# A four-layer graph network on eight cores: nodes interleaved by pairs, layer 0 and row sums moved forward, more zero matmuls, layer 3 weights applied after its aggregation

### What is the reference?

```python
h = max(_layernorm(x), 0);  x = x + L0(h, adj)   # small GCN on nodes 0..24, five groups, fused by a softmax
h = max(_layernorm(x), 0);  x = x + L1(h, adj)
h = max(_layernorm(x), 0);  x = x + L2(h, adj)
h = max(_layernorm(x), 0);  x = x + L3(h, adj)

# L1
agg = epsilon * x + einsum('bnm,bmd->bnd', adjacency, x)
h = silu(_rmsnorm(einsum('bnd,dh->bnh', agg, W1) + b1, rms_weight))
out = einsum('bnh,hd->bnd', h, W2) + b2

# L2
xn = (x - mu) * rsqrt(var + LN_EPS) * gamma + beta
s_out, s_in = rsqrt(sum(adj, axis=1)), rsqrt(sum(adj, axis=2))   # 0 where the sum is 0
L = eye - s_out[:, :, None] * adj * s_in[:, None, :]
pre = xn @ W_self + einsum('bij,bjf->bif', L, xn) @ W_neigh
out = softplus(pre)

# L3
d = power(sum(adj_matrix, axis=-1), -0.5)                         # 0 where infinite
norm_adj = adj_matrix * d[:, :, None] * d[:, None, :]
transformed = einsum('bnf,of->bno', node_features, W) + b
out = relu(einsum('bnm,bmo->bno', norm_adj, transformed))
```

### Which lines change?

- Input: epsilon is loaded as one element and spread over the partitions by a matmul, where it was loaded once for each partition. Loads of `x` (from pair 1 on) and stores put two neighbouring nodes on one partition, so that a piece is 1 KB where it was 512 B; the adjacency's rows, the copies of sums and the epsilon terms follow that order. Tile 0 of the adjacency is loaded after `w1` and `b1`, and gamma, beta and b3 are loaded apart and later.
- Layer 0: its gather and first matmuls come before the first adjacency tile on TensorE, and VectorE takes its relu earlier.
- Layer 1: four tiles are split where three were; the low part of tile 7 is made later. `b1` is prepared by ScalarE and GpSimd in place of VectorE. The aggregate is copied and split pair by pair. Row sums are added up and taken on TensorE earlier.
- Zero matmuls: their counts and places change (6, 9, 3, then 3, 4, and 3 in each of two blocks, and 2 ahead of layer 3).
- Layer 2: gamma and beta are folded into the weights. The last feature of the normalised block is replaced by ones, so that a weight row carries beta; one VectorE operation for each block goes away, and the neighbour product gets a 129th column that gives the row sum for layer 3's bias.
- Layer 3: the transposes and the product with `w3` ahead of the aggregation go away, and the product with `w3` replaces the transposes behind it. ScalarE makes the high part straight from the relu with the scale. GpSimd makes `x2` plus the scaled bias, and the output is `max(sum * s_in + that, x2)`.

```diff
...
-SPLIT = [3, 4, 5]
-LOWS = [3, 4, 5, 6, 7, 0, 1, 2]
+SPLIT = [3, 4, 5, 6]
+HIGHS = [3, 4, 5, 6, 7, 0, 1, 2]
...
+        def nodes_of(ap, k):
+            if k < 2:
+                return blk(ap, k)
+            return two(ap, k // 2).rearrange("p (n i) -> p n i", i=2)[:, :, k % 2]
+        def in_pairs(ap, q):
+            if q == 0:
+                return ap.rearrange("p (i n) -> p i n", i=2)
+            return ap.rearrange("p (n i) -> p i n", i=2)
+        def agg_pair(ap, q):
...
             def tile(j):
-                sp_.dma_start(raw[:, j, :], t_in["adjT"][j * P:(j + 1) * P, :]).then_inc(adj_in[j], 16)
...
+                rows_of = t_in["adjT"][j * P:(j + 1) * P, :]
+                if j >= 2:
+                    rows_of = t_in["adjT"][j // 2 * PAIR:(j // 2 + 1) * PAIR, :].rearrange("(p i) n -> p i n", i=2)[:, j % 2, :]
+                sp_.dma_start(raw[:, j, :], rows_of).then_inc(adj_in[j], 16)
...
-            nodes(EARLY, x_in)
+            nodes(1, x_in)
+            node_pairs(1, 1, x_in)
             sp_.dma_start(w0[:, 0:G0 * E0], t_in["w10"]).then_inc(w10_in, 16)
...
-            nodes(LATE, x_late_in)
+            node_pairs(2, 2, x_late_in)
...
-            for j in (3, 4, 5, 6, 7, 0):
+            nodes(0, x_first_in)
...
             sp_.dma_start(w1[:, :], t_in["L1_gnn_W1"]).then_inc(w1_in, 16)
-            sp_.dma_start(b1in[:, :], t_in["L1_gnn_b1"].partition_broadcast(2)).then_inc(w1_in, 16)
...
+            for row in (0, LOROW):
+                sp_.dma_start(b1in[row:row + 1, :], t_in["L1_gnn_b1"].partition_broadcast(1)).then_inc(w1_in, 16)
+            tile(0)
+            sp_.dma_start(rows[:, 0:HID + D], t_in["rows"][0:HID + D].partition_broadcast(P)).then_inc(w_in, 16)
             sp_.dma_start(weights[:, :], t_in["weights"]).then_inc(w_in, 16)
...
-                sp_.dma_start(out[q * PAIR:(q + 1) * PAIR, :].rearrange("(k p) d -> p k d", p=P),
-                              by_block(two(o, q))).then_inc(stored, 16)
+                rows_of = out[q * PAIR:(q + 1) * PAIR, :]
+                if q == 0:
+                    sp_.dma_start(rows_of.rearrange("(k p) d -> p k d", p=P), by_block(two(o, q))).then_inc(stored, 16)
+                else:
+                    sp_.dma_start(rows_of.rearrange("(p i) d -> p (i d)", i=2), two(o, q)).then_inc(stored, 16)
...
+            def spread_eps():
+                pe.wait_ge(eps_in, 16)
+                pe.wait_ge(ones_ready, 1)
+                mm(hid[0][:, HALF - 1:], ones[0:1, :], eps1[:, :], start=True, stop=True).then_inc(eps_mm, 1)
...
-                    pe.wait_ge(w_ready, 2)
+                    pe.wait_ge(w_ready, 1)
+                    pe.wait_ge(b1_done, 2)
...
-                    last = mm(acc2[1][:, k:k + 1], blk(rowsum, k), ones[:, 0:1], start=True, stop=True)
+                    last = mm(acc2[1][:, k:k + 1], nodes_of(rowsum, k), ones[:, 0:1], start=True, stop=True)
...
+            def turn_gamma_beta():
+                pe.wait_ge(l2_in, 16)
+                for i in range(2):
+                    last = mm(acc2[0][:, i:i + 1], gb_row[:, i * D:(i + 1) * D], ones[0:1, 0:1], start=True, stop=True)
...
+            def idle_bank():
+                pe.wait_ge(agg_lo, 2)
+                keep_busy(acc1[0], 3)
+            def fold_weights():
+                pe.wait_ge(fold_done, 1)
+                mm(acc2[1][:, P:P + D], fold[:, :], wneigh, start=True, stop=True)
+                mm(acc2[1][:, P + D:P + 2 * D], fold[:, :], wneigh, start=True, stop=False)
+                mm(acc2[1][:, P + D:P + 2 * D], fold[:, :], wself, start=False, stop=True).then_inc(fold_mm, 1)
...
-                    last = mm(blk(pair_bank[q], 2 + i), blk(nbT, 2 * q + i), wneigh, start=True, stop=True)
+                    last = mm(pair_bank[q][:, i * PQ:(i + 1) * PQ], blk(nbT, 2 * q + i), wn[:, :], start=True, stop=True)
...
-            def output_turn(q):
+            def output_weights(q):
                 pe.wait_ge(oT_copied, q + 1)
                 for i in range(2):
-                    last = nc.tensor.transpose(blk(out_bank[q], i), blk(oT, 2 * q + i), ident[:, :])
+                    last = mm(blk(out_bank[q], i), blk(oT, 2 * q + i), w3, start=True, stop=True)
...
-            keep_busy(turn, 7)
+            keep_busy(turn, 6)
+            spread_eps()
             layer0_degrees()
-            keep_busy(turn, 8)
+            keep_busy(turn, 9)
+            layer0_gather()
+            keep_busy(turn, 3)
             layer0_biases()
-            layer0_gather()
+            layer0_hidden()
             a1_tile(1)
-            layer0_hidden()
             pe.wait_ge(eps_ready, 1)
...
             for k in LATE:
                 eps_tile(k)
             layer0_spread()
-            for j in SPLIT:
-                a1_split(j)
-            a1_tile(6)
+            a1_split(3)
             a1_tile(7)
+            a1_split(4)
+            a1_split(5)
+            a1_split(6)
             eps_tile(0)
             a1_tile(0)
-            keep_busy(turn, 4)
+            keep_busy(turn, 3)
...
-            keep_busy(turn, 6)
+            turn_gamma_beta()
+            row_sums()
+            keep_busy(turn, 4)
             for s in range(1, NB):
                 hidden_turn(s - 1)
...
                     a2_tile(0, s - 4)
                     xn_turn(s - 4)
...
+                    idle_bank()
                 if s == NB - 1:
+                    pe.wait_ge(ws_done, 1)
                     a2_tile(1, 0)
                 second(s - 1)
                 if s == 1:
-                    row_sums()
...
             self_part(3)
             for j in (4, 5, 6, 7):
                 a2_tile(1, j)
-            turn3(0)
+            pe.wait_ge(xnT_copied, 3)
+            keep_busy(acc1[0], 2)
             neighbour_part(2)
-            transform3(0)
             neighbour_part(3)
-            turn3(1)
-            transform3(1)
...
             a3_half(2)
-            turn3(2)
             a3_pair(2, 2)
             a3_pair(3, 2)
-            transform3(2)
             a3_half(3)
-            turn3(3)
             a3_pair(2, 3)
             a3_pair(3, 3)
-            transform3(3)
...
                 a3_pair(2, j)
-            output_turn(0)
-            output_turn(1)
+            output_weights(0)
+            output_weights(1)
             a3_pair(3, 5)
-            output_turn(2)
+            output_weights(2)
             a3_pair(3, 6)
             a3_pair(3, 7)
-            output_turn(3)
+            output_weights(3)
...
-            act.dma_start(eps[:, :], t_in["L1_gnn_epsilon"].partition_broadcast(P)).then_inc(small_in, 16)
+            act.dma_start(eps1[:, :], t_in["L1_gnn_epsilon"].partition_broadcast(1)).then_inc(eps_in, 16)
...
             def v3_high(q):
-                act.wait_ge(v3_done, q + 1)
-                a(two(v3H, q), two(v3, q), ACT.Copy).then_inc(v3_hi, 1)
...
+                act.wait_ge(rd_done, q + 1)
+                act.wait_ge(r3_done, q + 1)
+                for k in (2 * q, 2 * q + 1):
+                    last = a(blk(v3H, k), blk(r3, k), ACT.Copy, scale=rd3[:, k:k + 1])
+                last.then_inc(v3_hi, 1)
...
+            a(h1H[:, SPLIT[0] * D:(SPLIT[-1] + 1) * D], h1[:, SPLIT[0] * D:(SPLIT[-1] + 1) * D], ACT.Copy).then_inc(h1_hi, 1)
+            for j in SPLIT:
                 split_hi(j)
-            for k in SPLIT:
-                act.wait_ge(h1_done, k)
-                a(blk(h1H, k), blk(h1, k), ACT.Copy).then_inc(h1_hi, 1)
-            for j in (3, 4, 5, 6, 7):
-                split_hi(j)
+            act.wait_ge(w1_in, 48)
...
+            a(b1R[0:1, :], b1in[0:1, :], ACT.Copy).then_inc(b1_done, 1)
+            a(b1hi[LOROW:, :], b1in[LOROW:, :], ACT.Copy).then_inc(w1_hi, 1)
+            split_hi(7)
             act.wait_ge(ln1_shift, 3)
             relu1(0)
-            split_hi(0)
-            act.wait_ge(w1_in, 32)
-            a(w1H[:, :], w1[:, :], ACT.Copy).then_inc(w1_hi, 1)
-            a(b1hi[:, :], b1in[:, :], ACT.Copy).then_inc(w1_hi, 1)
-            for g in range(2):
-                act.wait_ge(a1_mm, g + 1)
-                a(half(aggH, g), acc1[g][:, :], ACT.Copy).then_inc(agg_hi, 1)
+            for j in (0, 1, 2):
+                split_hi(j)
+            for q in range(NQ):
+                if q % 2 == 0:
+                    act.wait_ge(a1_mm, q // 2 + 1)
+                else:
+                    act.wait_ge(agg_lo, q)
+                a(agg_pair(aggH, q), in_pairs(two(acc1[q // 2], q % 2), q), ACT.Copy).then_inc(agg_hi, 1)
...
-            relu3(0)
             nb_copy(2)
             nb_copy(3)
-            r3T_copy(0)
+            relu3(0)
+            v3_high(0)
             relu3(1)
+            v3_high(1)
             softplus_abs(2)
-            r3T_copy(1)
-            v3_high(0)
             softplus_exp(2)
             softplus_log(2)
             softplus_abs(3)
...
+            dve.wait_ge(l0_c1, 1)
```

(149 more changed lines are left out.)

155 lines of the change are left out of this document (76 added, 79 removed).

### Where does the old version spend its time?

How to read it: one execution, slowest core, us unless ns; L and a number is a source line. 1 busy time by engine, 2 the same in 40 slices (tenths; PEclk the granted TensorE clock), 3 DMA queues, 4 the chain that set the end, 5 groups by cost and what they waited for, 6 DMA issues and landing times.

```text
span 107.3 us, 1547 instructions; the slowest of 8 cores (100.8 to 107.3 us)
## 1 busy us (share of the span) xinstructions
PE 91.9 (86%) x477; PEld 70.3 (66%) x477; DVE 75.1 (70%) x251; ACT 52.6 (49%) x122; POOL 28.3 (26%) x43
## 2 busy tenths in 40 slices
PE   4995199999999995997868699999979978999960
PEld 3661047987578443766666399977858667898940
DVE  4406307070969889999799999999773989833071
ACT  3330400998700292472436567676634988651330
POOL 0042003000000500299680455523450070430000
PEclk9999855556999999999999999999999999999999
DMA  2369999999410000000000000000000000000023
GB/s 58 85 217 307 352 340 338 315 334 246 159 62 0 0 0 0 0 0 0 0 3 0 0 6 0 3 0 0 0 0 6 0 0 0 0 0 6 0 82 113
DMA packets 4379, 8.13 MB, mean 76 GB/s; under 512 B 498, under 2 KB 2674, under 8 KB 4372
## 3 DMA queue, kind: packets, MB, share of 16 engines
q1 hardware_dynamic: 4084, 7.97, 23.2%
q10 hardware_dynamic: 288, 0.07, 0.3%
HBM read 7.52 MB, written 0.52 MB: 75 GB/s over the span
## 4 chain that ended last, share of the span: by engine, by line
PE 47%; DVE 23%; DMA 10%; issue 7%; ACT 6%; POOL 2%; SPq 1%; DVEq 0%
DMA raw<-in_adjT 10%; PE acc L236 5%; PE acc L229 5%; PE acc L226 5%; PE acc L227 5%; PE mlp L336 5%; PE hid L279 4%; DVE rowsum L702 3%; PE turn L289 3%; DVE adjL L691 3%; DVE xn L872 2%; PE acc L251 2%; DVE u L889 2%; POOL rs L1047 2%; PE acc L317 2%
## 5 line engine op out<-in xcount | busy, mean ns | idle before, releaser
L226 PE MATMUL acc<-adjH,v2H 128*128 128x512 f32 (+1 forms) x46 | 17.7, 384 | 0.6 <-ACT v2H L529 0.5
L229 PE MATMUL acc<-adjH,v2L 128*128 128x512 f32 (+1 forms) x46 | 16.4, 356 | 0.4 <-DVE v2L L876 0.4
L1047 POOL TENSOR_TENSOR rs<-ve,power 128x2 f32<-128x2 f32 (+3 forms) x7 | 6.5, 935 | 37.2 <-DVE ve L716 26.0
L227 PE MATMUL acc<-adjL,v2H 128*128 128x512 f32 (+1 forms) x46 | 16.3, 353 | 0.0
L236 PE MATMUL acc<-raw,h 128*128 128x512 f32 x20 | 11.2, 699 | 2.3 <-DMA raw<-in_adjT 2.3
L523 ACT ACTIVATE h<-x,sh,rs 128x128 f32<-128x128 f32 x8 | 3.4, 483 | 19.1 <-DVE sh L723 19.1
L336 PE MATMUL mlp<-weights,sT 128*128 128x128 f32 x64 | 8.8, 281 | 1.9 <-DVE x L911 1.9
L336 PEld LDWEIGHTS mlp<-weights,sT 128*128 128x128 f32 x64 | 7.8, 191 | 3.8 <-issue 1.8
L226 PEld LDWEIGHTS acc<-adjH,v2H 128*128 128x128 f32 x46 | 8.7, 189 | 2.3 <-ACT v2H L529 1.2
L222 PE MATMUL turn<-still 128*128 128x512 f32 x25 | 8.9, 503 | 1.5 <-DVE still L731 1.5
L229 PEld LDWEIGHTS acc<-adjH,v2L 128*128 128x128 f32 x46 | 8.7, 188 | 2.1 <-DVE v2L L876 0.8
(11 more groups left out here) (186 smaller groups left out, 200.0 us busy)
## 6 DMA issues: line engine op xcount, KB each, us to landing
raw<-in_adjT SPq DMA_DIRECT2D x8, 512.0 KB, 14.1
w<-in_w SPq DMA_DIRECT2D x2, 640.0 KB, 11.1
rows<-in_rows SPq DMA_DIRECT2D x1, 512.0 KB, 11.4
out<-w SPq DMA_DIRECT2D x4, 128.0 KB, 1.9
weights<-in_weights SPq DMA_DIRECT2D x1, 448.0 KB, 15.7
x<-in_x SPq DMA_DIRECT2D x1, 256.0 KB, 13.3
w<-in_L_gnn_W SPq DMA_DIRECT2D x1, 256.0 KB
x<-in_x SPq DMA_DIRECT2D x1, 192.0 KB, 7.4
```

What stands on the lines that cost most here:

```text
L226: mm(dst, sH, mH, start=start, stop=False)
L227: mm(dst, sH, mL, start=False, stop=False)
L229: return mm(dst, sL, mH, start=False, stop=stop)
L1047: return gp.tensor_tensor(dst, src, power[0:dst.shape[0], 0:n], ALU.pow)
```

### How fast was the old version?

| what | before |
|---|---|
| time, median of 3 runs (lowest to highest) | 108.67 us (108.27 to 108.84) |
| the profiled execution's own time | 109.28 us |
| its span on the slowest core (core 1) | 107.3 us |
| spans of the eight cores | 100.8 to 107.3 us |
| mean granted TensorE clock of the eight cores | 0.932 to 0.983 of full speed; core 1: 0.936 |
| TensorE matmul busy on core 1 | 91.9 us (86%) |
| VectorE busy | 75.1 us (70%) |
| ScalarE busy | 52.6 us (49%) |
| GpSimd busy | 28.3 us (26%) |
| moved by DMA | 8.13 MB in 4379 packets, nearly all of it before 33 us |

### What was expected?

TensorE was taken to bound the kernel from 13 us on, VectorE close behind between 40 and 75 us. Terms summed to 8.9 us, less 1.5 us for moved chains: 108.7 - 7.4 = 101.3 us, range 97.5 to 105.3 us.

### What happened to the run time?

Slower: a run takes 4.1% more time than it did.

The change made the kernel slower: 113.16 us in the median (112.65 to 113.24) against 108.67 us (108.27 to 108.84), a ratio of 1.041 with a 95% interval of 1.037 to 1.045. The profiled execution took 113.11 us; its slowest core (core 3) has a span of 111.3 us, the other cores 105.0 to 111.3 us.

A forecast was written before the change was run, and what follows sets the result against it.

The forecast's parts named there:

- Step 1: Front, 10 to 30 us: layer 0's first matmuls and zeros fill TensorE's wait; half of 6.8 us back, 3.4 us.
- Step 2: Middle of layer 1: row sums (1.96 us of TensorE) and additions move earlier, some VectorE work returns; 1.5 us won.
- Step 3: After layer 1's aggregation: VectorE's b1R item (0.73 us) leaves the chain; with the pairwise split, 1 us won.
- Step 4: Layer 2: eight VectorE items of 0.26 us go away, 2.1 us, partly hidden; 0.8 us won.
- Step 5: Layer 3: 1.7 us won at aggregation's start, 1 us from two rounds leaving TensorE's stream, 0.5 us back at output.
- The rival: Clock still drops; strided pair copies, VectorE folding, GpSimd bias work lengthen chains; gains cancel, 109.5 us; slower: 0.08.

The follow-up runs named there:

- run 27: Not a follow-up run: the words "with the broken run" mean the first run of zeros broken by epsilon's matmul; 27 of 32 counts slow cores.

### Why was the prediction wrong?

**Outcome.** Faster by 7.4 us was forecast, and the kernel became 4.5 us slower. Two placements of work are the main cause: a one-column matmul inside the first run of zero matmuls, and the row sums with their additions ahead of layer 1's first turn (the transposing of a block). With epsilon's one-element matmul moved behind the second run of zeros the kernel took 110.55 us (-2.6 us). With the rest of TensorE's first stream put back as well it took 109.73 us; this further 0.8 us is not clear, as the executions of the two overlap (110.25 to 112.33 and 108.15 to 110.7 us). With the row sums and their additions also put back it took 107.72 us (a further -2.0 us), 1.2 us below the kernel before on the same chip. Measured against the kernel before, the loss lies in the middle of the slowest core: from the first hidden product to the last copy of a turned (transposed) block it went from 28.4 to 33.25 us, +4.9 us, while all other stages together gained 0.7 us. The front lost nothing against the kernel before; there a gain that the change could have brought was thrown away.

**Step 1, the clock in the front (forecast: 3.4 us back; measured: nothing on the slowest core).** The idle time before the first adjacency tile was filled as thought, but the forecast assumed that TensorE would enter it at full speed. The changed stream breaks the first run of zeros after six, with a matmul of one column that holds TensorE for 0.51 us (4.32 to 4.83 us), and seven of eight cores then ran the next nine zeros at 0.47 us each, against 0.26 us with that matmul moved. On the slowest core the half speed lasted to about 24 us, and layer 0's first matmuls took 4.39 us, as long as at the low clock before (4.10 us). Layer 0's reduction (its last step, into `x`) began at 32.81 us, against 32.74 us. With TensorE's old stream put back (109.73 us) it began at 29.27 us on the slowest core of the trace, 3.5 us sooner than in either kernel, so the rest of the new front was a gain. The run that shows the cause moved the one-column matmul and put a seventh zero in its place; whether six zeros alone would have done the same was not tried. The pattern repeats: in four traces with the broken run 27 of 32 cores are slow in the next zeros, in four with seven zeros in a row the next eight take 2.1 to 3.3 us on all 32. The half speed up to 24 us is the worst form of it, and not needed for a time near 113 us: in the execution of 112.65 us no core has the mean clock of 0.96 that goes with it. Why the matmul matters is not measured; the Trainium skill says (TensorE: Matmul & The Clock Gate, Part 1: The HAM clock gate) that the default state is throttled and activity releases the throttle, and the traces agree as far as the first zeros take 0.48 to 0.49 us each in both kernels and later ones 0.26 us.

The size of the term was also too large from the start: it charged the low clock to 10 us of a window in which TensorE was busy for only 7.29 us. Over busy time the loss is 0.37 x 7.29 + 0.31 x 10 = 5.8 us, not 6.8 us.

**The clock column misled.** The changed kernel's slowest core has a granted clock of 1.00 from 10 to 24 us and a mean of 0.962; the kernel before has 0.59 in the same window and a mean of 0.936. Yet four float32 matmuls of 512 columns take 3.76 us in that stretch and 1.99 us later at 26.8 us. The column also reads 1.00 from 0 to 5 us on every core of both kernels, where the first zeros take 0.48 to 0.49 us each. The same page of the Trainium skill warns under "Seeing it yourself" that the clock events of a profile have been seen to be unreliable; here the durations disagree with them by a factor of 1.9. Later the column and the durations agree. Windows of the changed kernel and then of the kernel before, around the row sums (columns: us; busy us of PE, PEld, DVE, ACT, POOL; clock; DMA share, GB/s):

```profile
46.00:49.00 3.00, 0.76 (x4) 0.76 (x4) 2.97 (x4) 0.81 (x3) 2.79 (x4) 0.88 0.00 0
49.00:55.00 6.00, 6.00 (x24) 5.41 (x24) 3.54 (x11) 0.98 (x2) 2.06 (x2) 0.50 0.00 0
```

```profile
46.00:49.00 3.00, 2.86 (x18) 2.03 (x16) 2.96 (x4) 2.22 (x5) 2.92 (x3) 1.00 0.00 0
49.00:55.00 6.00, 3.81 (x28) 3.32 (x29) 5.10 (x12) 1.90 (x4) 4.62 (x5) 1.00 0.01 1
```

**Step 2, the row sums and additions (forecast: 1.5 us won; measured: the middle they stand in took 4.9 us longer, and 3.0 us of it came back with them).** This is the step that turned the sign. The forecast counted the matmuls that leave the loop and not what they stand in front of. VectorE now adds two adjacency tiles into the row sums (2.48 us) before it weighs the first two blocks (multiplies them by the norm's weights), TensorE waits 2.28 us for the sum with nothing to do, where six zeros filled the gap before, the granted clock is 0.50 (1.2 GHz) from 49 to 55 us, and at that speed the 16 row-sum matmuls take 3.57 us (1.95 us before), four zeros 1.92 us and the turn 0.85 us. The first turned block is copied 10.52 us after the first hidden product, against 3.51 us. The loop gives 2.1 us back.

```profile
48.24 3.57 PE L366 MATMUL acc<-ones,rowsum 128*128 128x1 f32 x16 [2.28 <-DVE rowsum L750]
51.67 2.05 PE L261 MATMUL turn<-still 128*128 128x512 f32 x4
```

Putting both back won 3.0 us of the 4.9 us in this stretch (30.26 us). No run isolates the other 1.9 us, but the trace of the changed kernel has a wait of 1.84 us in the loop that belongs to neither: TensorE needs the low part of layer 2's first block, and VectorE first makes the low part of tile 7, which the change moved to this place, and copies the folded weights. There the kernel before waited 0.50 and 0.40 us, and with both put back 0.95 us are left, besides 0.82 us for the folding operands.

```profile
66.97 0.50 PE L268 MATMUL acc<-adjH,v2L 128*128 128x512 f32 x1 [1.84 <-DVE v2L L913]
```

```profile
64.88 1.19 DVE L739 TENSOR_TENSOR adjL<-raw,adjH 128x1024 fp32r<-128x1024 f32 x1
...
66.19 0.27 DVE L967 TENSOR_SCALAR wn<-acc 128x128 f32<-128x128 f32 x1
66.38 0.28 DVE L968 COPY ws<-acc 128x128 f32<-128x128 f32 x1
66.58 0.34 DVE L913 SCALAR_TENSOR_TENSOR v2L<-xn,sc,v2H 128x128 fp32r<-128x128 f32 x1
```

A first way of putting them back, with VectorE waiting 1.15 us for GpSimd behind them, won only 1.1 us of the whole (112.07 us), since TensorE then waited 1.90 us one block later and its clock fell there. With the same edit but the additions left ahead of the weighing it took 115.61 us, so VectorE's order costs 3.5 us there. That is also 2.4 us more than the changed kernel: TensorE's early row sums alone were no loss as long as the additions stood in front.

**Step 3, b1 and the split by pairs (forecast: 1 us; measured: 1.9 us there, 2.3 us lost just before).** VectorE no longer holds up the first hidden product with `b1`, though its additions of three tiles end at 43.3 us, 1.0 us after the first pair's high part is there, and only then comes that pair's low part. The 2.3 us lie ahead of it, in the aggregation. With a fourth tile split, VectorE is one low part further behind, and TensorE waits 0.73 us for that of tile 5 and 1.25 us for that of tile 6; the slowest core before had no wait there. And the low part of `b1` went to GpSimd, beside VectorE's low part of tile 6, which TensorE waits for:

```profile
36.76 1.28 POOL L1112 TENSOR_TENSOR b1R<-b1in,b1hi 1x512 fp32r<-1x512 f32 x1
```

```profile
36.79 2.33 DVE L739 TENSOR_TENSOR adjL<-raw,adjH 128x1024 fp32r<-128x1024 f32 x1
```

The same operation took 1.20 to 1.22 us elsewhere, so 1.1 us of the 2.3 us coincide in time with GpSimd's 1.28 us. The Trainium skill has the rule (SBUF — State Buffer, Who interferes with whom): a VectorE instruction with two inputs in SBUF contends with a GpSimd instruction that reads SBUF. The trace agrees here and in layer 3. Neither the fourth split nor this placement was tried by itself.

**Step 4, layer 2 (forecast: 0.8 us; measured: 1.6 us, but not for the reason given).** The forecast took the gain from eight VectorE operations that go away. The two stages up to layer 2's last sum are 1.2 and 0.4 us shorter, yet these operations do not show there: the last turned blocks follow one another after 3.05, 3.06 and 2.28 us before and 3.05, 3.07 and 2.28 us after, and the last block's normalised value `xn` begins 5.48 us behind the last turned block before and 5.34 us after. The operation that makes it is what differs. The kernel before:

```profile
77.52 1.98 DVE L872 SCALAR_TENSOR_TENSOR xn<-xg,rs,rows 128x128 f32<-128x128 f32 x1 [0.44 <-POOL rs L1047]
```

```profile
77.45 1.89 POOL L1084 TENSOR_TENSOR h<-rows,sc 128x1024 f32<-128x1024 f32 x1
```

The changed kernel:

```profile
82.69 0.35 DVE L908 TENSOR_SCALAR xn<-r,mv2b,rs 128x127 f32<-128x127 f32 x1 [0.66 <-POOL rs L1083]
```

Before, GpSimd multiplied layer 3's bias by the scale just then, and on all eight cores VectorE's operation took 1.98 us beside it, where it took 0.35 us in the blocks ahead. The change moved that bias work into layer 3 and the operation became 1.6 us shorter, of which 1.2 us reach the end of the stage. So that part of the gain came by luck; that the collision is its cause is read from the traces, and no run isolates it. The other 0.4 us are not explained.

**Step 5, layer 3 (forecast: 1.7 us at the entry, 1 us for two later rounds that leave TensorE's stream, 0.5 us given back at the output, in all 2.2 us won; measured: a loss of 0.5 us).** The entry gained what was forecast: from the last matmul of layer 2's sum to the first of layer 3's aggregation 2.1 us, against 3.85 us, 1.7 us won. TensorE then ran into tile 4 with nothing to multiply, idle for 1.34 us, because VectorE took pair 2 behind a low part that waited for ScalarE, and its next low parts took 1.23 us in place of 0.61 us beside GpSimd's new bias work. With the order changed on these two engines the kernel took 112.07 us, 1.1 us less. The 1 us did not show: apart from the 1.34 us, the stretch from the first matmul of the aggregation to the last copy of its sum took 13.6 us before and after, with the product with `w3`, four matmuls for each pair where two transposes were, now in that stream. The output step cost 0.5 us, as forecast.

**The rival.** The strongest way to the other side named the low clock, the strided pair copies, VectorE's folding and GpSimd's bias work, with 109.5 us. The low clock and the bias work were real; the folding stands in the 1.84 us wait above, and its share is not isolated. The largest loss, work moved ahead of the loop's first link, was not in it, and any slowdown got a chance of 0.08.

### What carries over to other kernels?

Work moved into idle time is free only if it ends before the next link of the chain is ready: compare when the moved work's own inputs are there with when the instruction behind it could start, on every engine it touches. Where a run of zeros is to bring TensorE to full speed, a tiny matmul inside it is worth a run of its own (2.6 us here), and whether the zeros worked is read from the duration of equal matmuls, not from the clock column alone. When work goes to GpSimd or leaves it, look up which two-input VectorE operations run beside it. And a stage that gets shorter by the forecast amount has not shown the forecast's reason: compare the durations of single operations in it.

### What was not expected of the hardware?

- After six zeros and a matmul of one column (0.51 us) seven of eight cores ran the next nine zeros at half speed (4.1 to 4.2 us), and the slowest stayed there to about 24 us; after seven unbroken zeros eight more took 2.1 to 3.3 us on every core of four traces.
- The granted clock read 1.00 while matmuls took 1.9 times as long (3.76 us for four, 1.99 us later).
- VectorE's two-input operations took about twice as long or more beside GpSimd's: 2.33 us in place of 1.20 us, and 1.23 us in place of 0.61 us. In the kernel before it was 1.98 us in place of 0.35 us.
- With both parts put back, the one execution in which every core had a mean clock of 0.973 or more took 103.75 us; the nine others, whose slowest core had 0.932 to 0.948, took 107.2 to 108.2 us. One core with a low clock sets the time of all eight.
